# A graph layer pair with residual normalisation: 28 of the second pass's matrix loads moved into the first pass, and matrix loads fetched in pairs with 2 KB pieces

### What does this kernel compute?

```python
# x, h: (8192, 128); adj: (8192, 8192); W: (128, 128); b: (128,)
def layer0(x, adj, h):
    return 0.9 * (adj @ x) + 0.1 * h

def layer1(X, A, W, b):
    A_hat = A + eye(n)
    d = A_hat.sum(axis=1) ** (-0.5)
    return (d[:, None] * A_hat * d[None, :] @ X) @ W.T + b

x = layernorm(x + layer0(x, adj, h))
x = layernorm(x + layer1(x, adj, W, b))
```

### What was edited?

The 200 loads stay, and so does what is computed from them. Four things change. First, 28 second-pass loads of row blocks 0 to 7 are placed between the loads of row blocks 8 to 15 of the first pass ("M" in the strings; "S" multiplies by x alone, "D" by x and u); their sum goes into the PSUM bank that the block before has left, is added to the stored partial sum through `feat`, and is stored again. They have no direct step. Second, in row blocks 0 to 7 and in the second pass, two neighbouring groups are fetched together, in pieces of 2 KB, into two adjoining places; every row block now consists of two runs of 256 rows, so a load or a pair is issued as eight transfers. Third, there are four places always, two more in row blocks 0 to 7, and four more from the last blocks on. Fourth, direct steps in the first pass stop after row block 3 (they stopped after 9), and the order of row blocks in the second pass is another.

```diff
+class Fetch:
+    def __init__(self, first, count):
+        self.first, self.count = first, count
+        self.place = self.users = self.use = self.issue_at = None
+HOSTED = {8: "SDSDMDMSMMDS", 9: "SDSDMDMSMMDS", 10: "SDSDMDMMDDS", 11: "SDSDMDMMDDS",
+          12: "SDDDMDMMMDDS", 13: "SDDDMDMMMDDS", 14: "SDDDMDMMDDD", 15: "SDDDMDMMDDD"}
+MIDDLE_GROUPS = {8: (0, 1, 2, 3), 9: (0, 1, 2, 3), 10: (1, 2, 3), 11: (1, 2, 3),
+                 12: (2, 3, 4, 5), 13: (2, 3, 4, 5), 14: (3, 4, 5), 15: (3, 4, 5)}
+SECOND_ROWS = (0, 1, 14, 2, 4, 3, 15, 8, 5, 9, 6, 12, 10, 7, 13, 11)
+PAIRS = {0: (0, 1, 2, 3), 1: (0, 1, 2, 3), 2: (1, 2, 3, 0), 3: (1, 2, 3, 0),
+         4: (1, 2, 3, 0), 5: (1, 2, 0, 3), 6: (2, 0, 3, 1), 7: (2, 0, 3, 1)}
 def plan(rows, groups, steps_a_load):
-    loads, first, second = [], [], []
+    loads, first, middle, second, fetches = [], [], [], [], []
+    left = {row: list(range(row // 2, groups)) for row in range(rows)}
+    def fetch(*some):
+        fetches.append(Fetch(len(loads), len(some)))
+        for load in some:
+            at = len(loads) * steps_a_load
+            job = load.job
+            job.begin = at if job.begin is None else job.begin
+            job.first_u = at if job.first_u is None and load.with_u else job.first_u
+            job.end = at + steps_a_load - 1
+            loads.append(load)
     for row in range(rows):
         known = row // 2
-        late = {-(-(i + 1) * groups // known) - 1: i for i in range(known)}
+        job = Job("first", row, row)
+        first.append(job)
+        if row in PAIRS:
+            for pair in PAIRS[row]:
+                two = [Load(job, group, True, group < known) for group in (2 * pair, 2 * pair + 1)]
+                if loads and row + pair > 0:
+                    fetch(*two)
+                else:
+                    fetch(two[0])
+                    fetch(two[1])
+            continue
+        extra = Job("middle", len(middle), row - 8)
+        middle.append(extra)
         alone = iter(range(known, groups))
-        mine = [Load(row, late[at] if at in late else next(alone), True, at in late) for at in range(groups)]
-        first.append(Job(row, mine, len(loads), steps_a_load))
-        loads += mine
-    for i in range(rows):
-        row = i // 2 if i % 2 == 0 else rows - 1 - i // 2
-        mine = [Load(row, group, False, True) for group in range(row // 2, groups)]
-        second.append(Job(row, mine, len(loads), steps_a_load))
-        loads += mine
-    return loads, first, second
+        both = iter(range(known) if row < rows - 1 else (1, 2, 3, 4, 0, 5, 6))
+        hosted = iter(MIDDLE_GROUPS[row])
+        for kind in HOSTED[row]:
+            if kind == "M":
+                group = next(hosted)
+                left[extra.row].remove(group)
+                fetch(Load(extra, group, False, True))
+            else:
+                fetch(Load(job, next(both) if kind == "D" else next(alone), True, kind == "D"))
+    for number, row in enumerate(SECOND_ROWS):
+        second.append(Job("second", number, row))
+    todo = [(job, left[job.row]) for job in second]
+    todo[:2] = [(job, left[job.row][i:i + 2]) for i in (0, 2) for job in second[:2]]
+    for job, mine in todo:
+        if len(mine) % 2 == 1:
+            fetch(Load(job, mine[0], False, True))
+        for at in range(len(mine) % 2, len(mine), 2):
+            fetch(*[Load(job, group, False, True) for group in mine[at:at + 2]])
+    return loads, first, middle, second, fetches
...
-    SLOTS = 3
+    PLACES = 4
...
-    DIRECT_ROWS = 10
+    DIRECT_ROWS = 4
     def direct(s):
         load = LOADS[s // SPL]
-        return s % SPL == 0 and not (load.with_x and load.with_u) and (load.row < DIRECT_ROWS or not load.with_x)
+        alone = load.job.kind == "second" or load.with_x and not load.with_u and load.row < DIRECT_ROWS
+        return s % SPL == 0 and alone
...
+    EARLY, LATE, ALL_PLACES = PLACES, PLACES + 2, PLACES + 4
+    EARLY_GROUP, LATE_GROUP = 3, 1
+    LAST_X = max(k for k, load in enumerate(LOADS) if load.with_x and LATE_GROUP <= load.group < LATE_GROUP + 4)
+    LATE_FREE = SPL * LAST_X + SPL
+    last_user = {place: -1 for place in range(LATE)}
+    last_user.update({place: LAST_X for place in range(LATE, ALL_PLACES)})
+    uses = [0] * ALL_PLACES
+    for n, f in enumerate(FETCHES):
+        early = LOADS[f.first].job.kind == "first" and LOADS[f.first].row < 2 * EARLY_GROUP + 2
+        usable = [*range(PLACES), *range(EARLY, LATE * early), *range(LATE, ALL_PLACES * (f.first > LAST_X))]
+        if f.count == 2:
+            usable = [place for place in usable if place % 2 == 0]
+        taken = [range(place, place + f.count) for place in usable]
+        users, f.place = min((max(last_user[place] for place in places), places[0]) for places in taken)
+        mine = range(f.place, f.place + f.count)
+        f.users = sorted({last_user[place] for place in mine} - {-1})
+        f.use = uses[f.place]
+        uses[f.place] += 1
+        f.issue_at = max([SPL * users + SPL - 1 if users >= 0 else -1] + [before.issue_at for before in FETCHES[:n][-1:]])
+        for place in mine:
+            last_user[place] = f.first + f.count - 1
+    fetch_of = [f for f in FETCHES for _ in range(f.count)]
+    LAST_EARLY = max(k for k, f in enumerate(fetch_of) if EARLY <= f.place < LATE)
...
+    MIDDLE_FETCH, MIDDLE_ADD, MIDDLE_STORE = 25, 3, 4
...
+    RUNS = 2
+    RUN_BLOCKS = RB // RUNS
+    adj_d = adj.rearrange("(s q e b c) m -> s e q c b m", q=QN, e=2, b=RUN_BLOCKS, c=Q)
+    x_v = x.rearrange("(s q e r p) f -> s e q p r f", q=QN, e=2, r=R // RUNS, p=P)
+    h_v = h.rearrange("(s q e r p) f -> s e q p r f", q=QN, e=2, r=R // RUNS, p=P)
+    out_v = out.rearrange("(s q e r p) f -> s e q p r f", q=QN, e=2, r=R // RUNS, p=P)
+    x_d = x.rearrange("(s q e t a) f -> s e q a t f", q=QN, e=2, t=TILES, a=Q)
+    def runs_of(view, row):
+        return [view[row // 4, row // 2 % 2, row % 2 * RUNS + i] for i in range(RUNS)]
...
+        chunk = sb("chunk", [P, PLACES, RB, QCOLS])
+        PLACE_BYTES = RB * QCOLS * 4
+        place_at = [chunk_at + i * PLACE_BYTES for i in range(PLACES)]
+        place_at += [u_at + EARLY_GROUP * GROUP_BYTES + i * PLACE_BYTES for i in range(2)]
+        place_at += [x_at + LATE_GROUP * GROUP_BYTES + i * PLACE_BYTES for i in range(2)]
+        single = [nc.alloc_sbuf_tensor_at(f"single{i}", [P, RB, QCOLS], fp32, offset=at)
+                  for i, at in enumerate(place_at)]
+        paired = [nc.alloc_sbuf_tensor_at(f"paired{i}", [P, RB, 2 * QCOLS], fp32, offset=at)
+                  for i, at in enumerate(place_at[::2])]
+        x_whole = nc.alloc_sbuf_tensor_at("x_whole", [P, GROUPS, PAIR, F], fp32, offset=u_at + 2 * GROUP_BYTES)
...
+        def wait_places(eng, f):
+            for k in f.users:
+                if f.place >= LATE and k == LAST_X:
+                    eng.wait_ge(multiplied, LATE_FREE)
+                else:
+                    for load in range(fetch_of[k].first, k + 1):
+                        wait_place_free(eng, load)
...
+        def load_quadrants(eng, f, quadrants):
+            group, row = LOADS[f.first].group, LOADS[f.first].row
+            width = f.count * QCOLS
             for q in quadrants:
-                col = load.group * GCOLS + q * QCOLS
-                eng.dma_start(slot_view(k)[q * Q:(q + 1) * Q, :, :],
-                              adj_d[load.row, :, :, col:col + QCOLS]).then_inc(loaded[slot_of[k]], 16)
-
+                col = group // 2 * 2 * GCOLS + q * 2 * QCOLS + group % 2 * QCOLS
+                for i, run in enumerate(runs_of(adj_d, row)):
+                    eng.dma_start(view_of(f)[q * Q:(q + 1) * Q, i * RUN_BLOCKS:(i + 1) * RUN_BLOCKS, :],
+                                  run[:, :, col:col + width]).then_inc(loaded[f.place], 16)
+        LANDED = 16 * QN * RUNS
...
+            def fetch_middle(m):
+                sp.wait_ge(part_stored, 16 * (HOSTS + m))
+                sp.dma_start(feat, part[MIDDLE[m].row]).then_inc(middle_fetched, 16)
+            def store_middle(m):
+                sp.wait_ge(middle_ready, m + 1)
+                sp.dma_start(part[MIDDLE[m].row], feat).then_inc(middle_stored, 16)
...
+                if row > HOSTS:
+                    pe.wait_ge(middle_ready, row - HOSTS)
+            def begin_middle(m):
+                pe.wait_ge(part_ready, HOSTS + m)
...
+                elif job.kind == "middle":
+                    if s == job.begin:
+                        begin_middle(job.number)
+                    if s % SPL == 0:
+                        pe.wait_ge(ul_ready, 2 * (load.group + 1))
+                    acc.append((acc_u[(HOSTS + job.number + 1) % 2], *u_tiles(load.group), None))
+                    begin.append(s == job.begin)
+                    end.append(s == job.end)
...
+                if row >= HOSTS:
+                    act.wait_ge(middle_stored, 16 * (row - HOSTS + 1))
...
+            def add_middle(m):
```

(64 more changed lines are left out.)

83 lines of the change are left out of this document (31 added, 52 removed).

### What did one profiled run look like?

The page is one execution under the profiler, slowest core; times in us unless marked ns, Lnnn a source line. Parts: engine busy times, 40 slices in busy tenths (PEclk is TensorE's granted clock), DMA queues, the critical chain, the costliest instruction groups (busy, mean ns, idle before and its releaser), DMA issues.

```text
span 1674.3 us, 19279 instructions
## 1 busy us (share of the span) xinstructions
PE 1550.0 (93%) x6361; PEld 1146.8 (68%) x6361; DVE 1217.4 (73%) x1393; ACT 836.9 (50%) x1007; POOL 1269.0 (76%) x659
## 2 busy tenths in 40 slices
PE   1798999999999999999999999999998898897887
PEld 1465776777777777888888888887655565565554
DVE  3887787777676676676666655757788789687686
ACT  2464565455455455555545454535354455354454
POOL 3997888788777777677767665768787788686776
PEclk8998999999999999999999999999999999999999
DMA  9999999999999879899777877799999999999995
GB/s 246 282 312 310 316 327 309 296 299 304 260 283 265 251 205 256 227 245 260 216 228 224 246 212 199 224 255 287 307 321 311 313 320 323 292 318 288 284 296 139
DMA packets 466051, 454.40 MB, mean 271 GB/s; under 512 B 15136, under 2 KB 457760, under 8 KB 465952
## 3 DMA queue, kind: packets, MB, share of 16 engines
q1 hardware_dynamic: 254752, 243.44, 53.5%
q10 hardware_dynamic: 211200, 209.74, 43.6%
HBM read 440.53 MB, written 12.58 MB: 271 GB/s over the span
## 4 chain that ended last, share of the span: by engine, by line
PE 63%; DMA 12%; POOL 11%; issue 6%; DVE 3%; ACT 2%; SPq 2%; ACTq 1%; POOLq 0%; DVEq 0%
PE acc_x L537 13%; PE acc_x L530 12%; PE acc_x L531 12%; POOL a_lo L440 10%; DMA chunk<-in_adj_dram 7%; PE acc_x L546 6%; PE acc_u L537 6%; PE acc_u L530 6%; PE acc_u L531 6%; DMA chunk_late<-in_adj_dram 2%; ACT a_hi L666 1%; DVE chunk L793 1%; PE aux L618 1%; ACTq L289 1%; PE acc_u L609 1%
## 5 line engine op out<-in xcount | busy, mean ns | idle before, releaser
L440 POOL TENSOR_TENSOR a_lo<-chunk,a_hi 128x1024 fp32r<-128x1024 f32 x411 | 982.4, 2411 | 307.0 <-PE acc_u L537 151.2
L793 DVE STREAM_TRANSPOSE chunk<-chunk 128x1024 f32<-128x1024 f32 x517 | 616.7, 1216 | 76.3 <-DMA chunk<-in_adj_dram 76.2
L666 ACT ACTIVATE a_hi<-chunk 128x1024 fp32r<-128x1024 f32 x411 | 435.1, 1060 | 441.9 <-DVE chunk L793 204.0
L530 PE MATMUL acc_x<-a_hi,xs 128*128 128x512 f32 x1000 | 423.4, 423 | 4.3 <-ACT a_hi L666 4.2
L798 DVE TENSOR_TENSOR a_lo<-a_ps,a_hi 128x1024 fp32r<-128x1024 f32 x169 | 206.1, 1220 | 292.2 <-PE acc_u L537 176.2
L531 PE MATMUL acc_x<-a_hi,xs 128*128 128x512 f32 x1000 | 392.4, 392 | 0.0
L537 PE MATMUL acc_x<-a_lo,xs 128*128 128x512 f32 x1000 | 361.0, 406 | 30.0 <-POOL a_lo L440 27.2
L666 ACT ACTIVATE a_hi<-a_ps 128x1024 fp32r<-128x1024 f32 x169 | 173.1, 1024 | 155.0 <-PE acc_u L537 69.6
L537 PEld LDWEIGHTS acc_x<-a_lo,xs 128*128 128x128 f32 x1000 | 183.6, 189 | 86.8 <-POOL a_lo L440 45.7
L530 PEld LDWEIGHTS acc_x<-a_hi,xs 128*128 128x128 f32 x1000 | 189.2, 189 | 62.0 <-issue 15.8
L531 PEld LDWEIGHTS acc_x<-a_hi,xs 128*128 128x128 f32 x1000 | 189.1, 189 | 56.0 <-issue 18.0
(11 more groups left out here) (79 smaller groups left out, 1323.6 us busy)
## 6 DMA issues: line engine op xcount, KB each, us to landing
chunk<-in_adj_dram ACTq DMA_DIRECT2D x326, 512.0 KB, 9.0
chunk<-in_adj_dram SPq DMA_DIRECT2D x326, 512.0 KB, 8.8
chunk_late<-in_adj_dram ACTq DMA_DIRECT2D x38, 512.0 KB, 11.1
chunk_late<-in_adj_dram SPq DMA_DIRECT2D x38, 512.0 KB, 11.2
chunk_early<-in_adj_dram ACTq DMA_DIRECT2D x36, 512.0 KB, 8.8
chunk_early<-in_adj_dram SPq DMA_DIRECT2D x36, 512.0 KB, 9.2
rowbuf<-in_x_dram SPq DMA_DIRECT2D x32, 128.0 KB, 6.5
rowbuf<-in_L_gnn_h_dram SPq DMA_DIRECT2D x16, 256.0 KB, 9.1
```

Of the source, the lines that this page charges most:

```text
L440: nc.gpsimd.tensor_tensor(in_bands(lo_tiles(s)), by_tile(a_view(s)), in_bands(hi_tiles(s)).bitcast(fp32), ALU.subtract).then_inc(lo_pool, 1)
L530: nc.tensor.matmul(bank[:, :], high[:, tile + t, :], moving, start=first and t == 0, stop=False)
L666: nc.scalar.activation(in_bands(hi_tiles(s)), source, ACT.Copy).then_inc(hi_ready, 1)
L793: nc.vector.transpose(a_view(s), a_view(s)).then_inc(turned, 1)
```

### What were the times without the change?

| | before |
|---|---|
| time, median of 3 runs | 1682.23 us (1681.6 to 1686.41) |
| the profiled execution's own time | 1676.13 us |
| its span | 1674.3 us |
| busy share PE, PEld, DVE, ACT, POOL | 93%, 68%, 73%, 50%, 76% |
| HBM read, written | 440.53 MB, 12.58 MB |
| mean rate over the span | 271 GB/s |
| packets under 2 KB, of all | 457760 of 466051 |

### What happened to the run time?

New time over old: 1.0132, so slower.

| | before | after |
|---|---|---|
| time, median | 1681.91 us | 1703.15 us (1702.24 to 1708.67) |
| ratio | 1 | 1.0132, 95% interval 1.0099 to 1.0165 |
| span of the profiled execution | 1674.3 us | 1701.4 us |

The account below looks back on a forecast made before the run. Saturated transfers were taken to bound row blocks 1 to 6 and the second pass, TensorE blocks 8 to 15. Sum: 1682 - 24 - 22 - 20 + 10 = 1626 us, 8 times in 10 between 1585 and 1670.

Parts of the forecast that it names:

- Moving 28 loads: Second pass to row blocks 8 to 15: saves 28 x 7.0 = 196 us, costs 172 us at 6.1 each, gains about 24 us.
- 22 us from larger pieces and more places in the second pass: Second pass: pieces of twice the size and more places bring the 44 remaining loads from 7.0 to about 6.5 us.
- 20 us in blocks 0 to 7: Blocks 0 to 7, about 59 us each: 20 us gained in all, with TensorE and GpSimd already 98% and 84% busy.
- Fewer direct steps "give a little back": Row blocks 8 to 15, in pricing the moved loads: fewer direct steps return a little time; no size given.
- 10 us of new waits for the partial sum's round trip: Partial sum through one buffer in eight blocks, and last group's u needed earlier in second pass: about 10 us lost.
- The strongest way to end slower: Moved loads cost 8 us each through doubled ScalarE issues and partial sum's round trip, bigger pieces no faster: about 1720 us; slower 0.09.

### Why was the prediction wrong?

The main cause of the outcome is that the first pass lost some 48 us outside the moved work (19 in row block 0, 16 in blocks 4 to 7, 13 in blocks 8 to 15 even without the moved loads), while everything that was to gain gave only about 21: moving the 28 loads 9 us, the second pass with all its 72 loads 12 us. 48 - 21 is the 27 us by which the span grew. The forecast had 66 us of gains and 10 of losses. Stage lengths come from one trace each, and those of kernels that share a stage differ by some 5 to 9 us. Point by point:

- **Moving 28 loads, forecast 196 - 172 = 24 us: mechanism right, one size off.** With the 28 loads back in the second pass the changed kernel took 1712.2 us against 1703.2; the intervals of the ratios (1.0165, 1.0087 to 1.0242, against 1.0132, 1.0099 to 1.0165) do not tell these 9 us from nothing, but they rule out 24. By the traces a moved load cost 6.1 us in the first pass, as forecast. That the size is this good is partly luck: TensorE was priced at 5.3 us a load and took 5.7, and GpSimd, which makes two thirds of the low parts at 2.41 us each (6.4 us a load) and was to set the pace at times, added only 10 us of TensorE's waiting in all (12.6 us against 2.7). The size that was off is what a load saves: 6.4 us in the second pass and not 7.0, which is 17 us over 28 loads. The 7.0 was the length of the stretch divided by 72 loads. About 0.2 of the missing 0.6 us is that the changed second pass is quicker by 12 us over 72 loads. The rest fits a share of what stays, the partial sums, residuals and outputs of the 16 row blocks and their row work, now spread over 44 loads; no run shows that part by itself.
- **22 us from larger pieces and more places in the second pass: this step failed.** The rate was 306 GB/s before and 307 after. With all 72 loads back in it, the second pass was 12 us shorter than before (524 us against 536), 0.2 us a load where 0.5 was forecast, and larger pieces are not shown to be the reason. With every pair fetched as two loads in 1 KB pieces it took 351 us, within the 345 to 353 us of three kernels with pairs, and the total did not move measurably (1705.8 us). The kernel before with each load issued as eight transfers, in 1 KB pieces and in the old places, had a second pass of 527 us, so most of the 12 us may come from that. That the transfers were saturated was read rightly; that packets of double size would raise the rate was assumed, with no row behind it. The Trainium skill, "DMA: Bandwidth & Descriptors", section "Why small descriptors are slow (HBM only)", puts a fixed overhead of about three cycles on each packet, and calls joining packets worth while only at or below 256 B. By that 1 KB pieces have little left to gain, and the traces agree: in the second pass 291 to 312 GB/s with 1 KB, 302 to 314 with 2 KB.
- **20 us in blocks 0 to 7: this step failed, with the wrong sign (35 us lost).** It had read rightly that TensorE and GpSimd were busy for 98% and 84% of the stretch, but still granted a gain, and did not ask what else in the change acts there. Two things did. At the start, more matrix loads are issued ahead of x: its third piece lands 14 us later, its last one 13 us, and block 0 ends at 121 us instead of 102. With the first fetches put back, the last piece came as early as before, block 0 ended at 108, and the kernel took 1690.8 us (ratio 1.0105, 1.006 to 1.015). So 13 of the 19 us are the late x; the other 6 us stay open. And in blocks 1 to 7 the transfers, relieved or not, no longer set the pace: the DMA share fell from 1.06 to 0.86 while the time rose from 420 to 436 us. There the other thing acts, the direct steps and the order, told next.
- **Fewer direct steps "give a little back": wrong.** This priced them for TensorE, where a direct step (1.72 us) is dearer than a split one (1.3 us). For GpSimd and VectorE the split step is new work. In the kernel before, taking the direct steps of blocks 4 to 9 away cost nothing (ratio 0.9964, 0.9913 to 1.0015), and the changed order, which puts loads without u side by side, cost nothing that can be told (ratio 1.000, 0.995 to 1.005). Both together cost about 18 us (ratio 1.0105, 1.005 to 1.0161), more than the two singly. The traces place 9 us of it in blocks 4 to 7, which took 251 us before, 249 with the order, 255 with the steps, 260 with both and 267 in the changed kernel. In the changed kernel, with the first fetches put back, the old order, single fetches and the direct steps of blocks 4 and 5 took them from 266 to 255 us. So the pair holds some 9 to 11 of the 16 us of blocks 4 to 7, by adding it and by taking it away. In blocks 8 to 15 it gave only 3 us, within the scatter. The likely reading is that each uses up the slack that hides the other: where loads that GpSimd paces stand together and each has one low part more to make, TensorE runs dry. Its weight loads' wait for low parts in blocks 1 to 7 was 5.5 us before, 7.0 with the order, 14.4 with the steps, 21.0 with both, and 21.0 in the changed kernel. That wait alone does not prove it, since 14.4 us of it cost no time with the steps alone.
- **10 us of new waits for the partial sum's round trip: next to nothing seen.** In blocks 8 to 15 ScalarE waited 0.3 us, once, for such a store (9.0 us long, in block 8, where the chain of waits runs through it), and no such wait stands among TensorE's.
- **The strongest way to end slower, as forecast (moved loads at 8 us each, through doubled issues on ScalarE and the partial sum's round trip), was not what happened.** The chain of waits seemed to bear it out, with ScalarE's issuing at 3% of the span against 1%. But the kernel before with each load issued as eight transfers shows the same 3% and took 1671.4 us, ratio 0.9932: no loss, if anything a small gain.

Open: the 13 us of blocks 8 to 15, some 5 us of blocks 4 to 7 and 6 us of block 0. In blocks 8 to 15 without the moved loads TensorE's matmuls waited 12.5 us where it had not waited before, 9.8 of it for ScalarE's copies in the row work. The kernel before with eight transfers a load waited there 0.9 us for them, and the kernel before with fewer direct steps and the new order 2.2 us, so neither makes it alone. What does is not shown. The two-run row layout, the number of places, the splitting of x and h transfers and the `dynamic_dma_scratch_size=512` that the changed kernel also sets were not tried alone.

### What carries over to other kernels?

Price an item that you move by what leaves with it, not by the length of its stage over the number of items: transfers and row work that stay behind are spread over fewer. A step that is dearer on the busiest engine can be what keeps the second busiest off the path; two changes that are each free can cost together, so try them together before trusting either. When more is prefetched, look at what small, urgent transfer (here the x that the first block needs) now stands behind it. And before a few microseconds of a stage are put down to a cause, look how much the same stage differs between traces of kernels that share it.

### What did the runs show of the hardware?

- Balance between the two issuing queues mattered, in the one run that moved it, while the size of pieces did nothing measurable. With 247.65 and 209.75 MB on the queues of SyncE and ScalarE the kernel moved 272 GB/s and took 1690.8 us; with 350.95 and 106.45 MB it moved 227, its DMA share staying above 1.0 up to the tail, and took 2016 us. The Trainium skill, "DMA: Bandwidth & Descriptors", section "Issuing engines are not separate DMA queues", says that starting DMAs on several engines saves only the time on the sequencer. Here that time is part of it (an issue of a single load on SyncE went from 0.45 to 1.09 us in the median, and its queue held 16% of the chain), but what made the issues longer is not settled by this run.
- With the bytes shared as in the kernel before, an issue took 0.41 to 0.49 us in the median whether it described 256 KB or 512 KB, and whether its pieces were of 1 or 2 KB.
- Twice as many transfers of half the size did no harm (1671.4 us against 1676.8 before, in the same set of runs; ratio 0.9932, 0.9893 to 0.9971).
